# Quarter-size weight landings on two queues, and LayerNorm applies moved to VectorE

## What was changed

In the first block a weight matrix comes in four quarters of 1 MB. The landing buffer is split in two halves: SyncE's queue fills one, GpSimd's queue the other, and each has its own release; the four casts alternate between the engines. The first LayerNorm applies mean and deviation on VectorE as soon as they are known, and ScalarE makes the bf16 copy from the result; before, ScalarE computed the bf16 copy from the raw rows by scale and bias, and VectorE applied the LayerNorm after it. The second LayerNorm writes its output tile on VectorE in place of ScalarE. The negated product of mean and deviation, `nmr`, goes in both.

```diff
     def feed_weight(slot):
...
             for q in range(2):
-                B.waits("SP", land_free[0])
-                vldw = dma("SP", "dwl2",
-                           b2f[:].rearrange("p (k o) -> p k o", o=1024),
-                           w_src_half(m, q))
-                eng = "DVE" if (m + q) % 2 == 0 else "ACT"
-                cn = "cdv" if eng == "DVE" else "cac"
-                B.wait(eng, "dwl2", vldw)
-                B.waits(eng, wbuf_free[slot])
-                if eng == "DVE":
-                    vc = B.op(eng, lambda e, d=dst, q=q: e.tensor_copy(
-                        d[:, q * 4096:(q + 1) * 4096], b2f[:]), inc=cn)
-                else:
-                    vc = B.op(eng, lambda e, d=dst, q=q: e.activation(
-                        d[:, q * 4096:(q + 1) * 4096], b2f[:], AF.Copy), inc=cn)
-                ws.append((cn, vc))
-                land_free[0] = [(cn, vc)]
+                for jj in range(2):
+                    eng_d = "SP" if jj == 0 else "POOL"
+                    qn = "dwl2" if jj == 0 else "dwm2"
+                    B.waits(eng_d, land_free[jj])
+                    vldw = dma(eng_d, qn,
+                               b2f[:, jj * 2048:(jj + 1) * 2048].rearrange(
+                                   "p (k o) -> p k o", o=1024),
+                               w_src_qtr(m, q, jj))
+                    eng = "DVE" if (m + q + jj) % 2 == 0 else "ACT"
+                    cn = "cdv" if eng == "DVE" else "cac"
+                    B.wait(eng, qn, vldw)
+                    B.waits(eng, wbuf_free[slot])
+                    off = q * 4096 + jj * 2048
+                    if eng == "DVE":
+                        vc = B.op(eng, lambda e, d=dst, off=off, jj=jj:
+                                  e.tensor_copy(
+                            d[:, off:off + 2048],
+                            b2f[:, jj * 2048:(jj + 1) * 2048]), inc=cn)
+                    else:
+                        vc = B.op(eng, lambda e, d=dst, off=off, jj=jj:
+                                  e.activation(
+                            d[:, off:off + 2048],
+                            b2f[:, jj * 2048:(jj + 1) * 2048], AF.Copy),
+                            inc=cn)
+                    ws.append((cn, vc))
+                    land_free[jj] = [(cn, vc)]
             wready[m] = list(ws)
             for k in range(KB):
-                wpieces[m][k] = [ws[k // 4]]
+                wpieces[m][k] = [ws[k // 2]]
...
         B.wait("DVE", "cpe", vP)
         B.wait("DVE", f"dx0{j}", x0_dma[j])
-        B.wait("DVE", "cac", stt_guard[c])
+        B.wait("DVE", "cdv", stt_guard[c])
...
-        vnm = B.op("DVE", lambda e, j=j: e.tensor_scalar(
-            nmr[j][:], rstd[j][:], mnv[j][:, 0:1], -1.0,
-            ALU.mult, op1=ALU.mult), inc="cdv")
...
     def tail_b(s, c):
-        vnm = tail_state[c]
-        j = c % 2
-        B.wait("ACT", "cdv", vnm)
-        B.waits("ACT", x1c_free[0])
-        vcast = B.op("ACT", lambda e, c=c, j=j: e.activation(
-            x1c_bf[:], x1f[:, c * 1024:(c + 1) * 1024], AF.Identity,
-            scale=rstd[j][:, 0:1], bias=nmr[j][:, 0:1]), inc="cac")
-        B.wait("DVE", "cac", vcast)
         vx1 = B.op("DVE", lambda e, c=c, j=j: e.tensor_scalar(
             x1f[:, c * 1024:(c + 1) * 1024], x1f[:, c * 1024:(c + 1) * 1024],
             mnv[j][:, 0:1], rstd[j][:, 0:1], ALU.subtract, op1=ALU.mult),
             inc="cdv")
         x1_apply[c] = vx1
+        tail_state[c] = vx1
+
+    def tail_b(s, c):
+        vx1 = tail_state[c]
+        j = c % 2
+        B.wait("ACT", "cdv", vx1)
+        B.waits("ACT", x1c_free[0])
+        vcast = B.op("ACT", lambda e, c=c: e.activation(
+            x1c_bf[:], x1f[:, c * 1024:(c + 1) * 1024], AF.Copy), inc="cac")
         B.wait("PE", "cac", vcast)
...
     def ln2_out(s):
         for c in range(CPS):
...
             B.wait("DVE", "cdv", stt_val[c])
-            B.wait("DVE", "cac", ln2_prev_vo[0])
...
-            vnm = B.op("DVE", lambda e: e.tensor_scalar(
-                nmr2[:], rstd2[:], mnv2[:, 0:1], -1.0,
-                ALU.mult, op1=ALU.mult), inc="cdv")
-            B.wait("ACT", "cdv", vnm)
-            B.waits("ACT", osb_free[j])
-            vo = B.op("ACT", lambda e, c=c, j=j: e.activation(
-                o_sb[j][:], x1f[:, c * 1024:(c + 1) * 1024], AF.Identity,
-                scale=rstd2[:, 0:1], bias=nmr2[:, 0:1]), inc="cac")
-            ln2_prev_vo[0] = vo
+            B.waits("DVE", osb_free[j])
+            vo = B.op("DVE", lambda e, c=c, j=j: e.tensor_scalar(
+                o_sb[j][:], x1f[:, c * 1024:(c + 1) * 1024],
+                mnv2[:, 0:1], rstd2[:, 0:1], ALU.subtract, op1=ALU.mult),
+                inc="cdv")
             stt_guard[c] = vo
-            B.wait("POOL", "cac", vo)
+            B.wait("POOL", "cdv", vo)
```

More of the change, by code:

```diff
@@ L156, in build @@
     rstd = [sb(f"rstd{j}", [128, 1], F32) for j in range(2)]
-    nmr = [sb(f"nmr{j}", [128, 1], F32) for j in range(2)]
-    nmr2 = sb("nmr2", [128, 1], F32)
     lnst2 = sb("lnst2", [128, 12], F32)
@@ L233, in build, with w_src_qtr @@
     wptr = [0]
-    land_free = [[("cdv", v_ebc1)]]
-    def w_src_half(m, q):
+    land_free = [[("cdv", v_ebc1)], []]
+    def w_src_qtr(m, q, jj):
+        r0 = q * 512 + jj * 256
         if m < 4:
-            return dwT[m][q * 512:(q + 1) * 512, :].rearrange(
-                "(k p) o -> p k o", p=128)
+            return dwT[m][r0:r0 + 256, :].rearrange("(k p) o -> p k o", p=128)
         e = m - 4
-        return dewT[e * DM + q * 512: e * DM + (q + 1) * 512, :].rearrange(
+        return dewT[e * DM + r0: e * DM + r0 + 256, :].rearrange(
             "(k p) o -> p k o", p=128)
@@ L806, in tail_b @@
         x1_apply[c] = vx1
+        if s == 0 and c == 0:
+            emit_tap("x1", x1f[:, 0:1024], [("cdv", vx1)])
+        tail_state[c] = vx1
[6 more added lines that the diff above has]
+            x1c_bf[:], x1f[:, c * 1024:(c + 1) * 1024], AF.Copy), inc="cac")
         B.wait("PE", "cac", vcast)
@@ L974, in ffn_drain @@
             n += 1
-    ln2_prev_vo = [0]
     def ln2_out(s):
@@ L1072, in build @@
         if s == 0 and not fed_b2[0]:
-            wbuf_free[2] = list(land_free[0])
+            wbuf_free[2] = land_free[0] + land_free[1]
             feed_weight(2)
```

## What the kernel has to compute

```python
def _layernorm(x, axis=-1, eps=1e-5):
    m = jnp.mean(x, axis=axis, keepdims=True)
    v = jnp.var(x, axis=axis, keepdims=True)
    return (x - m) / jnp.sqrt(v + eps)

# linear attention, 16 heads of 64, causal, in chunks of 128
q = _phi(proj(Wq, bq)); k = _phi(proj(Wk, bk)); v = proj(Wv, bv)   # phi = elu + 1
def step(carry, inp):
    S, z = carry
    qi, ki, vi = inp
    scores = where(mask, einsum('bqd,bkd->bqk', qi, ki), 0)
    num = einsum('bqk,bkd->bqd', scores, vi) + einsum('bqd,bde->bqe', qi, S)
    kcum = jnp.cumsum(ki, axis=1) + z[:, None, :]
    den = jnp.sum(qi * kcum, axis=-1, keepdims=True)
    ...
attn = out @ Wo.T + bo

# top-2 of 8 experts, each a 1024x1024 matrix
gates = softmax(x @ gate_w.T + gate_b); top_gates, top_idx = top_k(gates, 2)
expert_out = einsum('bsh,eoh->bseo', x, expert_w) + expert_b
ffn = (take(expert_out, top_idx) * top_gates[..., None]).sum(axis=2)

x = _layernorm(x + attn(x))
x = _layernorm(x + ffn(x))
```

## Baseline

| | |
|---|---|
| median of 3 runs | 2884.68 us (2883.37 to 3010.74) |
| the profiled execution: its own time, and the span of its slowest core | 2883.93 us, 2882.4 us |
| spans of the 8 cores | 2870.5 to 2882.4 us |
| mean granted TensorE clock | 0.776 to 0.781 |
| TensorE matmuls busy | 1892.8 us (66%) |
| VectorE busy | 987.2 us (34%) |
| ScalarE busy | 588.8 us (20%) |
| chain that ended last | PE 54%, DVE 14%, DMA 13%, ACT 11%, issue 7% |

### Its profile

One profiled execution on the slowest core, in us unless ns is written; L12 is line 12 of the kernel. 1 busy time (PEld: TensorE's weight loads), 2 busy tenths in 40 slices (PEclk: granted clock), 3 DMA queues, 4 the chain that ended last, 5 costly groups with the idle time before them and its releaser, 6 DMA issues.

```text
span 2882.4 us, 26717 instructions; the slowest of 8 cores (2870.5 to 2882.4 us)
## 1 busy us (share of the span) xinstructions
PE 1892.8 (66%) x10144; PEld 901.7 (31%) x10144; DVE 987.2 (34%) x1488; ACT 588.8 (20%) x718; POOL 142.8 (5%) x265
## 2 busy tenths in 40 slices
PE   1635554945797448964599457974499546994496
PEld 0222221322343323432244223432244322442242
DVE  0233322243333423333232433334333432334333
ACT  1322111332003220132103320132102321033201
POOL 1000000000000000000000000000000000000000
PEclk8755686965799559976699667985599767995698
DMA  5540365420334113330234203340133202441131
GB/s 173 198 150 15 139 233 226 153 81 8 117 125 154 44 45 130 119 131 15 72 144 136 81 8 126 127 158 29 59 133 129 111 8 88 146 147 51 37 117 59
DMA packets 63347, 303.93 MB, mean 105 GB/s; under 512 B 8172, under 2 KB 8428, under 8 KB 43766
## 3 DMA queue, kind: packets, MB, share of 16 engines
q1 hardware_dynamic: 34326, 163.80, 16.4%
q0 software_dynamic: 28896, 138.43, 13.0%
HBM read 260.26 MB, written 41.94 MB: 105 GB/s over the span
## 4 chain that ended last, share of the span: by engine, by line
PE 54%; DVE 14%; DMA 13%; ACT 11%; issue 7%; DVEq 1%; POOL 0%; ACTq 0%; SPq 0%; POOLq 0%
PE q L919 26%; PE q L746 6%; PE q L383 6%; DMA wb<-ewT 5%; DMA wb<-escr 4%; PE q L438 3%; DMA xtl<-xT 3%; PE q L752 2%; PE q L444 2%; PE q L564 2%; ACT L842 1%; DVE x1f L766 1%; DVE x1f L904 1%; DVE S_f L636 1%; ACT wb L265 1%
## 5 line engine op out<-in xcount | busy, mean ns | idle before, releaser
L919 PE MATMUL q<-wb,x1t_bf 128*128 128x512 bf16 x4096 | 936.1, 392 | 108.2 <-DVE x1f L904 57.8
L919 PEld LDWEIGHTS q<-wb,x1t_bf 128*128 128x128 bf16 x4096 | 410.1, 101 | 633.9 <-issue 182.0
L933 DVE SCALAR_TENSOR_TENSOR x1f<-q,w_all,x1f 128x1024 f32<-128x1024 f32 x256 | 328.0, 1283 | 473.6 <-PE q L919 473.6
L383 PE MATMUL q<-xt_bf,wb 128*128 128x512 bf16 x1024 | 247.9, 400 | 126.0 <-DMA wb<-escr 42.2
L746 PE MATMUL q<-wb,attnTb 128*128 128x512 bf16 x512 | 185.4, 542 | 42.4 <-ACT attnTb L737 42.4
L406 ACT ACTIVATE etmp<-q,bqc_s 128x512 f32<-128x512 f32 x64 | 44.8, 700 | 810.9 <-PE q L383 802.3
L383 PEld LDWEIGHTS q<-xt_bf,wb 128*128 128x128 bf16 x1024 | 102.6, 102 | 266.0 <-issue 161.3
L199 POOL DMA_DIRECT2D wb<-escr x126 | 67.2, 533 | 1698.1 <-PE q L919 766.3
L564 PE MATMUL q<-qt_bf,ktz 128*128 128x128 bf16 x512 | 55.3, 289 | 138.9 <-DVE qtz L542 121.1
L766 DVE TENSOR_TENSOR x1f<-q,x0c 128x1024 f32<-128x1024 f32 x32 | 39.2, 1224 | 302.3 <-PE q L752 302.3
L680 PE MATMUL q<-vext_bf,msc_bf 128*128 128x65 bf16 x512 | 41.8, 206 | 135.0 <-DVE S_f L641 128.0
(11 more groups left out here) (86 smaller groups left out, 1649.8 us busy)
## 6 DMA issues: line engine op xcount, KB each, us to landing
wb<-escr SPq DMA_DIRECT2D x70, 1024.0 KB, 5.0
wb<-escr POOLq DMA_DIRECT2D x70, 1024.0 KB, 7.1
wb<-ewT SPq DMA_DIRECT2D x16, 2048.0 KB
escr<-wb SPq DMA_DIRECT2D x12, 2048.0 KB, 7.8
xtl<-xT POOLq DMA_DIRECT2D x64, 256.0 KB, 3.3
x0c<-x POOLq DMA_DIRECT2D x32, 512.0 KB, 4.4
out<-osb POOLq DMA_DIRECT2D x32, 512.0 KB, 2.9
wb<-escr SPq DMA_DIRECT2D x56, 256.0 KB, 3.0
```

The lines of the kernel that those rows point to most:

```text
L383: fn = lambda e, src=src, k=k, f=f: e.matmul(quad[2 + (f % 4) // 2][:, ((f % 4) % 2) * 512:((f % 4) % 2 + 1) * 512], src[:, k * 1024 + f * ...
L919: fn = lambda e, src=src, k=k, c=c, qi=qi, hh=hh: e.matmul(quad[qi][:, hh * 512:(hh + 1) * 512], x1t_bf[:, c * 1024 + k * 128: c * 1024 + ...
L933: e.scalar_tensor_tensor(x1f[:, c * 1024:(c + 1) * 1024], quad[qi][:], w_all[:, c * 8 + e_i: c * 8 + e_i + 1], x1f[:, c * 1024:(c + 1) * 1 ...
```

## Measured

Faster: a run takes 1.3% less time than it did.

The changed kernel takes 2846.26 us (median of 10 runs) against 2888.55 us for the kernel before, run beside it. The ratio of the runs is 0.9865, 95% interval 0.9838 to 0.9891: 1.35% or 39 us faster. A few executions in which one die runs at a lower clock and takes some per cent longer are in these medians (the longest is 3010.74 us before and 2959.19 us after) and are left out of every ratio here.

What follows compares the result with a forecast made beforehand. The prediction took alternating weight transfers and casts to set the first block's pace: 52 us saved there plus net 4 from the LayerNorms, 56 together, gives 2829 us, with 2790 to 2865 at 80%.

Steps and rivals of the forecast that it cites:

- what bounds the first block: First row block, weight loads: one landing buffer is transfer target and cast source in turn, so the two never overlap; 27.5 us per matrix.
- one quarter lands while the other is cast: First-block weight loads: quarters on two queues let transfer and cast overlap, with a pair's casts on two engines; 22.5 us per matrix.
- the 22.5 us per matrix: Late first block: estimated time per matrix with the new loads, against 27.5; 5 us saved for each of five matrices.
- the 52 us of the first block: Forecast saving of the new weight loads over the whole first row block: 52 us.
- the 13.14 us of a matrix's first transfer: First-block loads before the change: a transfer running beside the 2 MB store of the matrix before, 13.14 us.
- 18 + 5 us: First block: 18 us saved from 34.08 to 158 us, 5 between the last out-projection and its residual add.
- 25 + 4: First block: 25 us saved over five matrices from 363.03 to 500.35 us, 4 at the matrix after the residual add.
- 2.5 us per block: Second LayerNorm: VectorE's waits for ScalarE and small operations go, four 0.81 us passes come; 2.5 us saved per block, 20 in all.
- 0.5 us on each of 32 chunks: First LayerNorm: apply pass moves ahead of the attention division and ScalarE's cast; 0.5 us lost per chunk, 16 in all.
- the same sum: Forecast total: 52 us from the first block's loads plus net 4 from the LayerNorms, 56 us saved.
- The LayerNorm terms: Both LayerNorm changes together: 20 us saved by the second, 16 lost by the first, net 4 us saved.
- The way to end slower that I had named: In-order VectorE and GpSimd: quarters waiting for slots hold up row loads and evictions; 2910 us, chance of slower 0.03.

## Looking back

### Why the range held and the sum did not

**Outcome.** The change made the kernel 39 us faster (ratio 0.9865, interval 0.9838 to 0.9891); I had forecast 56 us and within 2% as the likelier side. The main cause is the first block, where weights are landed as float32, cast and stored: the new loads alone give 26 us (ratio 0.991). And they give it mostly by shorter casts. With the old 2 MB transfers on one queue and each cast merely cut in two, one piece on VectorE and one on ScalarE, the kernel was 22 us faster (0.9924), and a matrix took 25.53 us against 27.74 before and 25.18 with the full new loads.

**Right: what bounds the first block.** I read a landing buffer that serves in turn as target of a transfer and source of a cast. Every kernel that changed this alternation moved the time, the last one (22.32 us per matrix) by 42 us at the first operation of the second LayerNorm.

**Wrong: "one quarter lands while the other is cast".** This step failed, and with it the 22.5 us per matrix and the 52 us of the first block; 25.2 to 25.8 us and 21 us (loads alone, trace) were measured. The two quarters are issued at nearly the same moment on two queues and share the DMA engines, so in most pairs they land together: their casts start 0.2 us apart, run at the same time, and release the two halves for the next pair together. Between the turns the DMA engines then stand still, from 356 to 360 us on core 3 with no byte moved. Splitting a buffer gives two halves but not two phases. With both quarters on one queue the casts start 2.9 us apart on average and a matrix takes 24.16 us; with the store behind the next landing as well, 22.32 us. The same bytes in another order: 294 GB/s against 227 in the stretch of 360 to 440 us. The lockstep is not the whole account of the two queues: of the 80 pairs of the last five matrices in the changed kernel (ten on each core) 24 were more than 1 us apart, nine of them on core 6, which still took 25.0 us per matrix. What held it there is open. The Trainium skill, "DMA: Bandwidth & Descriptors", section "Queues, rings and completion order", says that each DMA engine takes turns, packet by packet, between the queue rows that have work. By that rule two equal transfers that run beside each other end together, and the trace agrees for the pair without a store: from 361 to 366 us the packets on core 3 carry 0.90 MB on GpSimd's queue and 0.94 MB on SyncE's, and the casts start at 367.73 and 367.92 us. For the pair ahead of it the rule alone is not enough. GpSimd's quarter was asked for at 343.51 us, yet its packets begin only at 349.3 us, when the 2 MB store on SyncE's queue is almost through; why is open. Nor do a store and a transfer on one queue run beside each other, as I had described the 13.14 us of a matrix's first transfer: before the change the store's packets fill 363 to 369 us and the transfer's follow.

**Mis-sized: the stretches beside it.** For the time up to 158 us and the last out-projection I had 18 + 5 us, and for the stretch of the experts 25 + 4. With the new loads alone the last residual add of the first block came 7.9 us earlier and the rest of the block was 13.5 us shorter. The failed step explains the 29 well: with one queue and the late store, where a matrix takes the 22.3 us that I had forecast, that part was 26.0 us shorter. It does not explain all of the 23: there the last residual add came only 15.8 us earlier, so about 7 us of that term were too much even with the overlap. Which wait takes them is open.

**Right in direction, the second LayerNorm.** I forecast 2.5 us per block from the waits of VectorE for ScalarE (35.9 us in 24 waits, now 0.0) and the 0.81 us pass in place of them. Measured are 2.7 us per block, and 16 us for that part alone (0.9944) where I had 20.

**Right in direction, the first LayerNorm.** I forecast 0.5 us on each of 32 chunks, 16 us lost; alone it costs 11 us (1.0037). VectorE's timeline on core 5, kernel before (start us, us, engine, line, operation), from the end of one chunk's LayerNorm to the division of the next (`rden`):

```profile
956.28 0.16 DVE L783 RECIPROCAL rstd<-sdev 128x1 f32<-128x1 f32 x1 [0.49 <-ACT sdev L780]
956.55 0.21 DVE L786 TENSOR_SCALAR nmr<-rstd,mnv 128x1 f32<-128x1 f32 x1
956.68 0.20 DVE L696 RECIPROCAL rden<-q 128x8 f32<-128x8 f32 x1
```

The same place in the changed kernel:

```profile
934.41 0.16 DVE L791 RECIPROCAL rstd<-sdev 128x1 f32<-128x1 f32 x1 [0.49 <-ACT sdev L788]
934.68 0.81 DVE L794 TENSOR_SCALAR x1f<-x1f,mnv,rstd 128x1024 f32<-128x1024 f32 x1
935.41 0.20 DVE L704 RECIPROCAL rden<-q 128x8 f32<-128x8 f32 x1
```

From the reciprocal to the next chunk's division it is 1.00 us and was 0.40. That is 0.6 us, and the stretch from the first to the last residual add, which holds three such places, grew by 1.8. The fourth chunk of a block has no division behind it, and no stretch shows its 0.5 us. Before the change this pass stood ahead of a wait for the gate's product: on core 5 it ran at 964.91 us and VectorE then sat idle for 2.48 us.

**Why the total still fell in the range.** That is owed to the width of the range and in part to luck, not to the reading of the loads: with 21 us in place of 52 the same sum gives 25 us saved, or about 2860 us, still below the upper end of 2865. In the traces the loads fell short by 31 us. The LayerNorm terms gave back a little more than forecast: 2.7 x 8 - 1.8 x 7 is 9 us, where I had 4. The stretch of the experts was 0.9 us shorter in each of six blocks (5 us), which no part of the change explains and which one execution cannot tell from chance. The way to end slower that I had named, in-order engines held up by the quarters' casts, did not show: with the new loads alone the stretches of the later blocks stay within 0.6 us.

**What is open.** In the one profiled execution of the changed kernel two cores (0 and 1) needed 27.8 us per matrix, as before the change, and the other six 24.9 to 25.5. On core 1 GpSimd's quarter takes 13.5 to 14.1 us to land behind the store and 8.3 to 10.5 without it, against 12.5 to 13.3 and 7.6 to 9.7 on core 3. With the new loads alone the same two cores took 25.2 and 25.0 us, so it did not come back there. No run was made to find the reason.

### What to carry to other kernels

Cutting a landing buffer in two need not overlap anything: here both halves were asked for at once on two queues that share the DMA engines, and most pairs landed, were consumed and were released in step. Look at the start times of the consumers of the two halves in the trace, and for stretches in which the DMA engines move nothing. Here it helped to send both halves down one queue (24.16 us per matrix in place of 25.18) and to put the store that waits for the last of them behind the next landings (22.32). When an in-order engine takes a pass over from another, ask for both places: the pass saved 2.7 us a block where the engine had waited for the other's result, and cost 1.8 us where it stood ahead of work that others waited for.

### What the runs showed of the hardware

- Two 1 MB transfers issued within 0.02 us of each other on SyncE's and GpSimd's queue, one of them behind a 2 MB store, released their casts within 0.2 us. GpSimd's quarter moved its first packet 5.8 us after it was asked for, near the end of the store. On cores 0 to 5 it was 5.4 to 6.2 us in every such pair late in the first block, against 1.4 to 4.0 us where no store was ahead. The reason is open.
- With all eight cores loading, a core's DMA engines moved 294 GB/s (85% busy) where the order of work let them, against 227 GB/s (61%) before. The Trainium skill, "DMA: Bandwidth & Descriptors", section "Bandwidth", gives about 358 GB/s as the limit of the memory for one core while both cores of a pair stream. In the stretch of 360 to 440 us no core of any run got above 294 GB/s; over 5 us, from 357 to 362 with both quarters on one queue, core 3 moved 387 GB/s, and whether its neighbour was streaming just then is not known.
- On both engines the time goes nearly with the columns when casting float32 to bf16 in SBUF: VectorE 2.29 us for 4096 and 1.23 us for 2048 columns, ScalarE 3.62 and 1.92 us, and side by side neither slowed the other.
